# GpSimd as a third masking engine, serial jobs moved later among the units, sums of the head moved, and adjacency loads held until xT is in

## What was changed

`MASKED_BY` gets a third letter, `g`: GpSimd multiplies the exponentials by a bf16 tile of ones and zeros (`edges`). Of the 64 units 44, 20 and 0 were masked by VectorE, TensorE and GpSimd; now it is 40, 13 and 11. In the first chunk TensorE has eight before and after. `edges` takes the place of `ceiling` in the second layer too (a product instead of a minimum), and all eight are made by VectorE, four of them ahead of the second chunk. Most serial jobs are put at later units. The sums for the head's bias (`vsum`, `unorm`, `xsum`) are moved and joined. The queue that loads waits for both halves of xT before it issues the adjacency tiles; the load of `bo` goes to ScalarE's queue. TensorE gets eight products ahead of the first work instead of five.

```diff
 HEADS = 4
-MASKED_BY = "sssmsssm" * 4 + "sssm" * 4 + "ssmm" * 4
+MASKED_BY = "sssm" * 4 + "ssgm" * 4 + "sssg" * 4 + "ssgm" * 3 + "ssmm"
 PE_AT = {
-    1: [("stack", 2)], 2: [("values", 0)], 3: [("stack", 3)], 5: [("vsum", 0)],
-    37: [("ctx", 0)], 41: [("ctxT", 0)], 43: [("wo", 0)], 47: [("x1T", 0)], 49: [("h", 0)], 51: [("fi", 0)],
-    53: [("ctx", 1)], 55: [("ctxT", 1)], 57: [("wo", 1)], 61: [("x1T", 1)], 67: [("h", 1), ("fi", 1)],
+    0: [("vsum", 0)], 1: [("stack", 2)], 2: [("values", 0)], 3: [("stack", 3)],
+    37: [("ctx", 0), ("unorm", 0)], 43: [("ctxT", 0)], 47: [("wo", 0)], 53: [("x1T", 0)], 55: [("h", 0), ("fi", 0)],
+    57: [("ctx", 1)], 61: [("ctxT", 1)], 63: [("wo", 1)], 65: [("x1T", 1)], 67: [("h", 1), ("fi", 1)],
 }
 ACT_AT = {
     2: [("v", 0)], 3: [("stack", 3)],
-    33: [("acc0", 0)], 36: [("acc1", 0)], 42: [("ctxT", 0)], 48: [("x1T", 0)], 50: [("h", 0)], 52: [("fi", 0), ("acc0", 1), ("acc1", 1)],
-    56: [("ctxT", 1)], 62: [("x1T", 1)],
+    31: [("acc0", 0)], 35: [("acc1", 0)], 43: [("ctxT", 0)], 51: [("acc0", 1), ("acc1", 1)], 52: [("x1T", 0)], 55: [("h", 0), ("fi", 0)],
+    61: [("ctxT", 1)], 63: [("x1T", 1)],
 }
 DVE_AT = {
-    -1: [("stack", 2), ("nonedge1", 0)], 1: [("xsum", 1)], 3: [("vbias", 0)], 5: [("nonedge3", 0)], 12: [("nonedge5", 0)], 18: [("nonedge7", 0)],
-    28: [("too_far", 0)],
-    37: [("div", 0)], 43: [("y", 0), ("stats", 0)], 45: [("norm", 0)], 46: [("ceiling0", 0)], 47: [("needed", 0)], 48: [("ceiling1", 0)], 50: [("h", 0)],
-    51: [("ceiling2", 0)], 53: [("div", 1)], 54: [("att0", 0)], 56: [("att1", 0)], 57: [("y", 1), ("stats", 1)], 58: [("att2", 0)], 59: [("norm", 1)],
-    60: [("ceiling3", 0), ("att3", 0)], 61: [("ceiling4", 0)], 62: [("ceiling5", 0)],
-    63: [("h", 1)], 64: [("att0", 1), ("att1", 1), ("att2", 1), ("att3", 1)], 67: [("att4", 1), ("att5", 1)],
+    -1: [("stack", 2), ("nonedge1", 0)], 3: [("vbias", 0)], 5: [("nonedge3", 0)], 12: [("nonedge5", 0)], 14: [("edges5", 0)],
+    18: [("nonedge7", 0)], 22: [("edges7", 0)], 29: [("edges1", 0)], 33: [("edges3", 0)],
+    37: [("div", 0), ("unorm", 0)], 43: [("too_far", 0)], 46: [("y", 0), ("stats", 0)], 48: [("norm", 0)], 51: [("edges0", 0)], 55: [("h", 0)],
+    56: [("edges2", 0)], 57: [("div", 1)], 58: [("att0", 0)], 59: [("att1", 0)], 60: [("needed", 0)], 61: [("att2", 0)], 62: [("y", 1), ("stats", 1)],
+    63: [("norm", 1), ("att3", 0)],
+    64: [("h", 1), ("edges4", 0)], 67: [("att0", 1), ("att1", 1), ("att2", 1), ("att3", 1), ("att4", 1), ("att5", 1), ("edges6", 0)],
 }
+POOL_AT = {41: [("uroot", 0)], 47: [("rstd", 0)], 62: [("rstd", 1)]}
 MASK_TILES = (1, 3, 5, 7)
+CONTEXT_LAG = [[3, 3, 3, 3, 3, 3, 2, 2], [3, 3, 3, 3, 3, 3, 2, 2], [3, 3, 3, 3, 3, 3, 2, 2]]
+
 RING_JOBS = (("ctx", 0), ("h", 0), ("fi", 1))
-ACT_CEILINGS = (6, 7)
-
-CONTEXT_LAG = [[3, 3, 3, 3, 3, 3, 2, 2], [3, 3, 3, 3, 3, 3, 2, 2], [3, 3, 3, 3, 3, 3, 2, 2]]
-
-WARM = 5
+WARM = 8
 OUT_GROUPS = ((0, 1, 2), (3, 4, 5), (6, 7))
 NORM_GROUPS = ((0,), (1,), (2,))
...
 def masked_count(u):
-    return u + 1 - MASKED_BY[:u + 1].count("m")
+    return MASKED_BY[:u + 1].count(MASKED_BY[u])
 def build_fast(nc, sems, needed, needed_made, out_done, x, xT, adjT, Wq, Wk, Wv, Wo, bo, W, a, out):
...
         unorm = sb("unorm", [128, 1], F32)
         uroot = sb("uroot", [128, 1], F32)
         bound = sb("bound", [128, 1], F32)
-        denbias = sb("denbias", [128, 1], F32)
         xT_sb = sb("xT_sb", [D, N], F32)
         raw = sb("raw", [128, T, N], I32)
-        ceiling = sb("ceiling", [128, T, N], BF16)
+        edges = sb("edges", [128, T, N], BF16)
         nonedge = sb("nonedge", [128, len(MASK_TILES), N], BF16)
         stack = sb("stack", [128, 2, PAIRS, N], F32R)
         vst = sb("vst", [128, T, H, HD + 1], F32)
...
             sp.dma_start(wq[:], Wq).then_inc(wqk_in[0], 16)
             sp.dma_start(xT_sb[:, halves[1]], xT[0][:, halves[1]]).then_inc(xT_in[1], 16)
             sp.dma_start(wv[:], Wv).then_inc(wv_in, 16)
+            sp.wait_ge(xT_in[0], 16)
+            sp.wait_ge(xT_in[1], 16)
             for t in range(4):
                 load_raw(t)
             store_parts(1)
...
                 load_raw(t)
             load_parts(0)
             sp.dma_start(x_sb[:], x[0].rearrange("(t p) d -> p t d", p=128)).then_inc(x_in, 16)
-            sp.dma_start(bo_row[:], bo.rearrange("(o d) -> o d", o=1)).then_inc(bo_in, 16)
             sp.dma_start(wo[:], Wo).then_inc(wo_in, 16)
             sp.wait_ge(too_far_made, 1)
...
             def value_sums():
-                pe.wait_ge(taken["v"], 1)
+                pe.wait_ge(taken["cc"], 1)
                 pe.wait_ge(xsum_made, 1)
                 pe.wait_ge(weights_spread, 2)
                 for g in range(NG):
-                    mm = pe.matmul(acc[:, 388 + g:389 + g], wvpad[:, g].rearrange("p h w -> p (h w)"), xsum[:], **kw)
+                    mm = pe.matmul(acc[:, HALF + 2 * D + 3 + g:HALF + 2 * D + 4 + g], wvpad[:, g].rearrange("p h w -> p (h w)"), xsum[:], **kw)
                 mm.then_inc(full["vsum"], 1)
-                folded_squares()
             def unit(u):
                 c, t, h0, per = plan.units[u]
...
                     if MASKED_BY[u] == "m":
                         pe.wait_ge(exp_done, u + 1)
+                    elif MASKED_BY[u] == "g":
+                        pe.wait_ge(pool_masked, masked_count(u))
                     else:
                         pe.wait_ge(masked, masked_count(u))
                 if t == 0:
...
                     if c > 0:
                         wait_once(acc_read, 1 if c == 1 else c * NG)
                     else:
-                        pe.wait_ge(taken["vsum"], 1)
+                        pe.wait_ge(taken["v"], 1)
                 for i, (u, at) in enumerate(at_of):
                     mm = pe.matmul(acc[VW * i:VW * i + HD + 1, acc_cols(c, g)], vst[:, t, g * HG + i],
                                    weights[:, u % BUFFERS, at:at + w], start=(t == 0 and (c == 0 or g == 0)), stop=(t == T - 1 and (c == 0 or g == NG - 1)))
...
                 ps = step_place(name, c)
                 tiles = tiles_of[c]
                 w = width_of[c]
-                if name == "ctx":
+                if name == "unorm":
+                    pe.wait_ge(usq_made, 1)
+                    mm = pe.matmul(ps[:, 0:2], ones[:], usq[:], **kw)
+                elif name == "ctx":
                     for g in range(NG):
                         pe.wait_ge(acc_read, c * NG + g + 1)
...
             act.dma_start(w_of[:], W).then_inc(consts_in, 16)
             with nc.allow_non_contiguous_dma(reason="a is 256 numbers"):
                 act.dma_start(acol[:], a.rearrange("o (c d) -> d (o c)", c=2)).then_inc(consts_in, 16)
+            act.dma_start(bo_row[:], bo.rearrange("(o d) -> o d", o=1)).then_inc(bo_in, 16)
             act.wait_ge(pool_step, 1)
             act.activation(warm[:], ones[:, 0:1], ACT.Exp)
             make_picks()
...
                 high = halves_of[s][:, 0, cols]
                 pool.tensor_tensor(squares[s][:, cols], high, high, ALU.mult).then_inc(squares_made[s][c], 1)
+            def mask_unit(u):
+                c, t, h0, per = plan.units[u]
+                to = weights[:, u % BUFFERS].rearrange("p (h n) -> p h n", h=per)
+                pool.wait_ge(edges_made[t], 1)
+                pool.wait_ge(exp_done, u + 1)
+                pool.tensor_tensor(to, to, edges[:, t, cols_of[c]].unsqueeze(1).to_broadcast([128, per, width_of[c]]),
+                                   ALU.mult).then_inc(pool_masked, 1)
+
             def inverse_roots(c):
                 tt = slice(*CHUNKS[c])
                 pool.wait_ge(vareps_made, c + 1)
...
             pool.tensor_scalar(wh[:, D:D + 1], setup[:, D + 1:D + 2], ALPHA - 1.0, None, ALU.mult)
             pool.tensor_copy(wh[:, D + 1:D + 2], setup[:, D + 1:D + 2])
             pool.tensor_copy(wh[:, 0:D], setup[:, 0:D]).then_inc(folded_made, 1)
-            pool.wait_ge(unorm_made, 1)
-            pool.tensor_tensor(uroot[:], unorm[:], half[:], ALU.pow).then_inc(uroot_made, 1)
             pool.wait_ge(bo_in, 16)
             link(pool.tensor_copy(bo_parts[0:1, :], bo_row[:]))
             link(pool.tensor_tensor(bo_rest[:], bo_row[:], bo_parts[0:1, :], ALU.subtract))
             link(pool.tensor_copy(bo_mid[:], bo_rest[:]))
             pool.tensor_copy(bo_parts[VW:VW + 1, :], bo_mid[:])
             pool.tensor_tensor(bo_parts[2 * VW:2 * VW + 1, :], bo_rest[:], bo_mid[:], ALU.subtract).then_inc(bo_made, 1)
-            for c in range(len(CHUNKS)):
-                inverse_roots(c)
+            pool.wait_ge(bo_made, 1)
+
+            for u in range(UNITS):
+                for name, c in POOL_AT.get(u, []):
+                    if name == "uroot":
+                        pool.wait_ge(taken["unorm"], 1)
+                        pool.tensor_tensor(uroot[:], unorm[:], half[:], ALU.pow).then_inc(uroot_made, 1)
+                    else:
```

(57 more changed lines are left out.)

## The program it belongs to

```python
# layer 0: 8 heads of 16 dims
q, k, v = (x @ Wq, x @ Wk, x @ Wv)                       # split into heads
scores = einsum('bhqd,bhkd->bhqk', q, k) / sqrt(16)
scores = where(adj[:, None] > 0, scores, -1e9)
ctx = einsum('bhqk,bhkd->bhqd', softmax(scores, -1), v)
x = layernorm(x + ctx.reshape(b, n, 128) @ Wo + bo)
# layer 1: one head, additive scores
h = x @ W.T
e = leaky_relu((h @ a1)[:, :, None] + (h @ a2)[:, None, :], 0.2)
att = softmax(where(adj > 0, e, -9e15), axis=2)
x = layernorm(x + att @ h)
```

## Where the time went without the edit

| | before |
|---|---|
| time, median of 3 runs | 137.04 us (134.22 to 137.04) |
| the profiled execution | 136.24 us; span of its slowest core 134.5 us, of the others 128.0 to 133.5 us |
| busy, share of the span | TensorE 113.2 us (84%), VectorE 96.8 us (72%), ScalarE 88.1 us (65%), GpSimd 22.8 us (17%) |
| chain that ended last, by engine | TensorE 59%, VectorE 14%, ScalarE 9%, issue 8%, DMA 5%, GpSimd 2% |
| granted TensorE clock, mean | 0.955 to 0.971 on the eight cores |

### Profiler output for the unedited kernel

How to read it: one execution, slowest core, us unless ns; L and a number is a source line. 1 busy time by engine, 2 the same in 40 slices (tenths; PEclk the granted TensorE clock), 3 DMA queues, 4 the chain that set the end, 5 groups by cost and what they waited for, 6 DMA issues and landing times.

```text
span 134.5 us, 2399 instructions; the slowest of 8 cores (128.0 to 134.5 us)
## 1 busy us (share of the span) xinstructions
PE 113.2 (84%) x887; PEld 60.8 (45%) x891; DVE 96.8 (72%) x178; ACT 88.1 (65%) x113; POOL 22.8 (17%) x47
## 2 busy tenths in 40 slices
PE   6059999799999999995999499949897999999900
PEld 6025467442222222244446155324443589889800
DVE  4024447977899998986988985337588756999960
ACT  4303677987999999999897661697786455400330
POOL 7005422010005900000000500000020002070340
PEclk9999999968999999999999977999999999999985
DMA  1798099999994000000000000000000000000033
GB/s 52 180 321 286 18 309 188 172 402 248 173 166 83 2 5 0 0 0 0 5 0 0 0 5 0 0 0 0 5 0 0 5 0 2 0 7 0 5 80 90
DMA packets 6533, 9.46 MB, mean 70 GB/s; under 512 B 1010, under 2 KB 3700, under 8 KB 6516
## 3 DMA queue, kind: packets, MB, share of 16 engines
q1 hardware_dynamic: 6100, 9.18, 27.8%
q10 hardware_dynamic: 416, 0.07, 0.3%
HBM read 7.67 MB, written 1.57 MB: 69 GB/s over the span
## 4 chain that ended last, share of the span: by engine, by line
PE 59%; DVE 14%; ACT 9%; issue 8%; DMA 5%; POOL 2%; DVEq 0%; SPq 0%; ACTq 0%; POOLq 0%
PE acc L624 19%; PE slot L595 13%; PE slot L603 6%; DMA xT_sb<-in_xT 5%; PE slot L511 5%; ACT weights L809 5%; PE slot L686 4%; DVE weights L1017 3%; DVE atts L1091 3%; PE slot L523 2%; DVE stats L1047 2%; ACT stack L791 2%; PE acc L569 1%; PE slot L669 1%; DVE x L1217 1%
## 5 line engine op out<-in xcount | busy, mean ns | idle before, releaser
L809 ACT ACTIVATE weights<-slot,shift 128x1024 f32<-128x1024 f32 x64 | 67.6, 1140 | 13.3 <-PE slot L595 6.9
L1017 DVE SCALAR_TENSOR_TENSOR weights<-raw,weights 128x1024 f32<-128x1024 int32 x44 | 52.9, 1235 | 9.6 <-ACT weights L809 9.6
L624 PE MATMUL acc<-weights,vst 128*17 128x256 f32 (+1 forms) x384 | 35.0, 480 | 0.0
L595 PE MATMUL slot<-stack 64*128 64x256 f32 (+1 forms) x192 | 26.8, 368 | 1.4 <-ACT stack L791 1.1
L595 PEld LDWEIGHTS slot<-stack 64*128 64x128 f32 x192 | 14.4, 187 | 22.5 <-ACT weights L809 12.1
L624 PEld LDWEIGHTS acc<-weights,vst 128*17 128x17 f32 x384 | 8.9, 100 | 15.0 <-issue 7.6
L686 PE MATMUL slot<-hst,atts 128*128 128x129 f32 x128 | 15.7, 276 | 0.0
L686 PEld LDWEIGHTS slot<-hst,atts 128*128 128x128 f32 x128 | 15.1, 192 | 0.2 <-issue 0.2
L938 POOL TENSOR_TENSOR rstd<-vareps,minus_half 128x2 f32<-128x2 f32 (+1 forms) x3 | 3.8, 1269 | 63.2 <-DVE vareps L1054 63.2
L1091 DVE SCALAR_TENSOR_TENSOR atts<-query_exp,key_floor,ceiling 128x256 f32<-128x256 f32 (+2 forms) x20 | 12.1, 656 | 0.2
L603 PE MATMUL slot<-nonedge,minus 128*128 128x512 bf16 x36 | 11.6, 397 | 0.6 <-issue 0.6
(11 more groups left out here) (161 smaller groups left out, 113.3 us busy)
## 6 DMA issues: line engine op xcount, KB each, us to landing
raw<-in_adjT SPq DMA_DIRECT2D x8, 512.0 KB, 9.6
stack<-k_scratch SPq DMA_DIRECT2D x8, 128.0 KB, 4.4
stack<-q_scratch SPq DMA_DIRECT2D x8, 128.0 KB, 6.7
xT_sb<-in_xT SPq DMA_DIRECT2D x2, 256.0 KB, 7.0
k_scratch<-k_halves SPq DMA_DIRECT2D x1, 512.0 KB, 3.5
q_scratch<-q_halves SPq DMA_DIRECT2D x1, 512.0 KB, 6.3
x_sb<-in_x SPq DMA_DIRECT2D x1, 512.0 KB, 10.5
out<-ctxn SPq DMA_DIRECT2D x2, 192.0 KB, 2.4
```

What stands on the lines that cost most here:

```text
L595: mm = pe.matmul(ps[:, at:at + w], stack[rows, 1, pair, t * 128:(t + 1) * 128], stack[rows, 0, pair, cols_of[c]], start=(j == 0), stop=(j ...
L624: mm = pe.matmul(acc[VW * i:VW * i + HD + 1, acc_cols(c, g)], vst[:, t, g * HG + i], weights[:, u % BUFFERS, at:at + w], start=(t == 0 and ...
L809: act.activation(weights[:, u % BUFFERS], place(("unit", u))[:], ACT.Exp, bias=shift[:], scale=SCALE).then_inc(exp_done, 1)
L1017: dve.scalar_tensor_tensor(out=to, in0=raw[:, t, cols_of[c]].unsqueeze(1).to_broadcast([128, per, w]), scalar=0.0, in1=to, op0=ALU.is_gt, ...
```

## On the chip

Run time went up by 5.5%.

The changed kernel is slower: 143.0 us median of ten runs (142.03 to 145.52) against 135.94 us (134.22 to 137.19), ratio 1.055, 95% interval 1.048 to 1.061. The profiled execution has spans of 135.5 to 141.7 us on the eight cores (before: 128.0 to 134.5 us).

A forecast was written before the change was run, and what follows sets the result against it. Bounds: xT's landing at the head, a full TensorE in the first chunk, TensorE plus serial-chain waits in the other two. 137.04 - 2.5 (masks) - 0.7 (jobs) - 2 (head) = 131.8, rounded to 132.0 us, range 128.5 to 135.3.

The forecast's parts named there:

- what it adds is off the path: GpSimd's 11 masks, 2.1 us each and 23 us in all, have three pairs of lag before the product needs them.
- VectorE's work was counted at 3.5 us less: On VectorE, four masks of 1.235 us go and two edge tiles of about 0.7 us come.
- the strongest way to the other side: SBUF streaming slows VectorE's 28 masks by 0.25 us each, adjacency traffic eats 2 us and 1 more: 138.3 us; slower 0.07.
- a gain of 0.7 us for jobs placed later: In the later two chunks, jobs further behind their producers take 0.7 us off TensorE's 6.6 us of idle time.
- the head: At the start, holding the adjacency tiles back leaves the queues to xT and the weights: 2 us for earlier landing.
- 2.5 us for seven masks fewer on TensorE: In the later two chunks seven units lose two masking matmuls each, 3.8 us of TensorE's work, counted as 2.5 us.

## Review

### Why the prediction was wrong

The prediction was 132.0 us (128.5 to 135.3), faster by over 2% with 0.69. Measured: 143.0 us, slower by 5.5%.

**The main cause: a multiplication of two SBUF tiles on GpSimd stops VectorE's two-input instructions while it runs.** The changed kernel without its eleven GpSimd products (those units unmasked) took 135.8 us, so the products cost 7.2 us of the 143.0. Eleven unused products added to the kernel before, for which only GpSimd's own next work waited, took it from 135.6 to 149.1 us; with two fills of the same tile in place of each product it took 138.8 us, and no mask was longer than 1.31 us on its slowest core. With the unused products VectorE's masks last up to 3.15 us in place of 1.22, and a two-input operation on one element a partition lasts 1.85 us in place of 0.16. In the changed kernel VectorE is busy 14.8 us longer with the products than without (107.7 against 92.9). Of its 44 masks four had left its list, worth 4.9 us; it paid three times that.

**The step that failed: "what it adds is off the path".** It looked at GpSimd as an engine of its own, with 23 us of work and slack of three pairs. The size was right for a product that meets nothing (2.11 us at the least, 2.1 was estimated), but the median was 2.40 us and the eleven took 27.7 us, as VectorE's masks stop GpSimd too. What was not asked is whose time that is: VectorE's work was counted at 3.5 us less and came out 10.9 us more (107.7 against 96.8). Before the change VectorE was busy 13.6 of 15 us from 30 to 45 us and 14.1 of 15 us from 45 to 60 us, so there was little idle time for stops to fall into: in the changed kernel TensorE waits for VectorE's masks 0.7, 0.9 and then 2.1 us between 39 and 50 us, where it had been full. The interference was named as the strongest way to the other side, at a fifth more for each mask and half of it coming through, 3.5 us. It is not a fifth of each mask but a stop to the end of the product for those that begin during one, and none for the rest (the median mask stays at 1.22 us). The chance of 0.07 was far too low for it.

**The second miss: what moving the jobs moves with it.** The prediction counted a gain of 0.7 us for jobs placed later. The range flags (one per partition, which say whether an input needs the exact path), stored and loaded back by two transfers of 0.5 KB, went with them from unit 28 to unit 43, and on five of the eight cores ScalarE then stood still for 6.5 to 7.8 us after unit 51. Without the two transfers (127 of the 128 flags left out of the decision), and with the masks divided as before, the changed kernel takes 129.2 us; with them 135.8 us (and the wait on all eight cores). So the later jobs, the earlier head and the absence of the flags are together worth 6.7 us (135.9 to 129.2), where 2.7 us had been counted for the first two, and the flags at their new place take 6.6 us of it back. (What the flags cost at their old place, 49 to 65 us, was not tried.) TensorE is busy 43.0 of 45 us from 60 to 105 us then, 38.4 before. In the changed kernel itself the transfers cost less, 143.0 against 141.0 us without them, since TensorE waits there for GpSimd's mask anyway (3.05 us) and with it ScalarE.

**Right in size: the head.** Making the adjacency loads wait for xT was counted at 2 us. Alone in the kernel before it gives 1.9 us (135.6 to 133.7 us, ratio 0.985, 0.977 to 0.992). The reason fits the slow cores alone: the first half of xT took 3.4 to 6.7 us before (median of the cores 4.4), 3.1 to 5.8 (4.1) with the wait alone and 2.9 to 5.3 (4.1) in the changed kernel. The median core's first exponential came 2.3 us earlier in the changed kernel, but not in the kernel with the wait alone; there only the slowest core's did, from 19.0 to 18.1 us. In the changed kernel the eight products of xT with Wk and Wq are faster too, 0.61 to 0.85 us each in the mean of a core for 0.83 to 0.98 before, behind 3.6 to 3.8 us of TensorE work in place of 2.5. The prediction had no term for that. No run changed the number of products ahead of the first work, or the queue of `bo`, alone.

**Not earned: 2.5 us for seven masks fewer on TensorE.** With no masks on GpSimd and the flags' transfers in place, 13 masks on TensorE and 51 on VectorE took 1.011 of the time before (1.005 to 1.017), 20 and 44 took 1.001 (0.996 to 1.006). Taking seven masks off TensorE gained nothing where VectorE got them, an engine nearly as full. Where nobody did (eleven units unmasked, 13 masks on TensorE and 40 on VectorE) the ratio was 0.985 (0.972 to 0.997), some 2 us less than with 20 and 44, four masks fewer on VectorE included. So the 2.5 us were within reach only for masks that cost no other engine anything.

**What stays open.** The flags' transfers cause ScalarE's wait, as it is in no core's trace of the two kernels without them and on 26 of 32 cores of the four kernels that have them at the new place. The mechanism was only argued: a page of instructions is fetched in that stretch by a queue of its own, and could stand behind the flags' packets. Two things in the traces bear on it. On 25 of those 26 cores ScalarE went on 13.4 to 16.0 us after the store of the flags was issued, whether the store landed after 8 us or after 15 (on the last one after 8.9 us). And the 16 KB packet of instructions moved in that stretch took 2.7 us on the slowest core of the changed kernel, and 0.9 to 1.3 us on the eight cores of the kernel without the flags and with the masks divided as before. But that packet had arrived by 77.8 us and ScalarE went on at 88.7 us, so its own length doesn't explain the wait. Before the change the packet that moved shortly after the store was as slow (2.2 to 3.6 us) and no core showed such a wait. Against a delay by the store alone stands that on one core of the changed kernel the store had landed by 80.5 us and ScalarE went on only at 88.5 us. The two transfers were left out together, so which one it is was not tried. Moving the flags back to an early unit, in place of leaving them out, was not tried either.

### What to carry to other kernels

Before giving work to an idle GpSimd, ask which inputs both it and VectorE read from SBUF: when VectorE is nearly full and its instructions have two SBUF inputs, products on GpSimd are paid for by VectorE as well (14.8 us of stops for 27.7 us of products here, more than the 13.5 us that eleven masks of its own would have cost). Fills left those instructions alone, but stopped some with one input. Judge such an offload by VectorE's busy time and by the durations of its smallest instructions, as one that grows from 0.16 to 1.86 us and ends with GpSimd's instruction was held up by it and not by its data. And when a list of jobs is shifted, look at the small transfers that hang on it: two of 0.5 KB cost 5% of the time at one place, and at another no core showed a wait for them.

### What the runs showed of the hardware

- GpSimd's product of 128 x 1024 f32 by a bf16 tile takes 2.11 us at the least and stops VectorE's two-input instructions that begin during it, whatever their size (one element a partition 1.86 us for 0.16, a mask up to 3.16 for 1.22). Operations on one element a partition with one input took 0.14 us beside it, as they do alone. Four of VectorE's normalisations of 128 x 128 f32, with one tile and two columns as inputs, took 4.74 us beside two products and 1.10 us alone, so instructions with a single full tile as input can be stopped too.
- The stop goes both ways, and the engine that is in first goes on: a product took up to 3.22 us beside the masks of the changed kernel, and 11.54 us beside masks that followed each other without a gap for 9 us, which kept their 1.21 us.
- GpSimd's fill of the same tile (0.95 us) leaves VectorE's masks at 1.22 us in the median and 1.31 us at the most on the slowest core, but a conversion from int32 to bf16 took 1.12 us beside one, 0.69 alone, and four normalisations 2.34 us, 1.10 alone. The Trainium skill, page SBUF — State Buffer, section Who interferes with whom, draws the same line: an instruction with two SBUF inputs contends with a GpSimd instruction that reads SBUF and not with one that only writes it, while `tensor_scalar` can enter a two-port mode, in which VectorE contends with GpSimd. That these conversions and normalisations ran in such a mode, no run here shows.
- 128 words of four bytes written to DRAM took 7 to 16 us from their issue to the issue of the load that waits for them, and ScalarE stood still for up to 7.8 us at a place where such transfers went, and not there without them.
